# Attention in groups of four heads: stacked value products, one output transpose a batch, and modulation rows spread by DMA

## The edit

The work of attention now goes in groups of four heads. The value products of four heads go into the four groups of 32 rows of PSUM at once. The values lie in two arrays: 9 columns a head, and 25 columns a head with 16 zeros first, so that two products accumulate into the same rows and one tile holds all sixteen heads. One copy, one transpose and one normalisation a batch take the place of two. The four rows of modulation come from one product on 8 partitions, pass through a DRAM tensor and are spread to all partitions by DMA; the output bias times its gate is one of them and is added to x by GpSimd, in place of a bias matmul. The output weights are loaded again in the new order of heads. In the front the transpose of the next chunk goes ahead of the projections of this one, and the head loads of chunks 2 and 3 are issued among the first rows of maxima.

```diff
 
...
 
 
         r = Region()
-        qp, kp = (r.take(4 * TOK).rearrange("p (g t) -> p g t", g=4) for _ in range(2))
+        qp, kp = (r.take(4 * TOK).rearrange("p (c g t) -> p c g t", c=NCHUNK, g=4) for _ in range(2))
         qk_c = [[r.take(512) for _ in range(2)] for _ in range(2)]
-        v_aug = r.take(NT * H * (DH + 1)).rearrange("p (t h c) -> p t h c", t=NT, h=H)
-        prob = [r.take(512) for _ in range(4)]
-        o_sb = [r.take(512) for _ in range(2)]
+        v_hi = r.take(NT * HH * (17 + DH)).rearrange("p (t n c) -> p t n c", t=NT, n=HH)
+        v_lo = r.take(NT * HH * (DH + 1)).rearrange("p (t n c) -> p t n c", t=NT, n=HH)
+        prob = [r.take(512) for _ in range(8)]
+        o_sb = r.take(512)
         o_nat = r.take(TPB * P).rearrange("p (t e) -> p t e", t=TPB)
         oT = r.take(TPB * P)
         y_att = [r.take(TPB * P).rearrange("p (t e) -> p t e", t=TPB) for _ in range(2)]
         mx = [r.take(TPB * HH).rearrange("p (t h) -> p t h", t=TPB) for _ in range(2)]
         mx_T = [r.take(TPB * P) for _ in range(2)]
-        den = r.take(16)
-        ones_t = r.take(512)
...
-        def pe_mod_rows(pe, turn):
-
-            m = mod[0]
-            kind = ROW_KINDS[turn][0]
-            pe.wait_ge(m["col_done"], 1 if turn < 2 else 2)
-            for g in range(2):
-                n = 2 * turn + g
-                if n >= 3:
-                    pe.wait_ge(m["bc_read"], n - 2)
-                for b in range(4):
-                    mm = pe.matmul(ps[:, 3 + n % 3, b * P:(b + 1) * P],
-                                   modc[:, 0, kind, 4 * g + b:4 * g + b + 1].to_broadcast([P, P]), ident[:],
-                                   start=True, stop=True)
-                mm.then_inc(m["bc_mm"], 1)
-
...
@@ -389,49 +368,79 @@
 
             x_chunk(0)
             sp.dma_start(ct[:], ct_in).then_inc(s_in["ct"], 16)
-            sp.dma_start(wmod[:, 0], wmod_in[:, 0]).then_inc(s_in["wmod"], 16)
-            sp.dma_start(wattn[0][:], wattn0_in).then_inc(s_in["attn"], 16)
+            sp.dma_start(wmod[:, 0, 0:2, :], wmod_in[:, 0, 0:2, :]).then_inc(s_in["wmod"], 16)
+            sp.dma_start(wattn[0][:, 0:3, :], wattn0_in[:, 0:3, :]).then_inc(s_in["attn"], 16)
+            sp.dma_start(wmod[:, 0, 2:6, :], wmod_in[:, 0, 2:6, :]).then_inc(s_in["wmod_rows"], 16)
             sp.dma_start(bcol[:], bcol_in).then_inc(s_in["bias"], 16)
             x_chunk(1)
             sp.dma_start(brow[:], brow_in.unsqueeze(0).to_broadcast([P, 2, P])).then_inc(s_in["brow"], 16)
             x_chunk(2)
             x_chunk(3)
-
-        def sp_heads(sp):
-            s = l0
-            sp.wait_ge(s["ones"], 1)
-            sp.dma_start(kp[DH:P:32, :, :].rearrange("p g t -> p (g t)").rearrange("p (a n) -> p a n", n=512),
-                         ones_t[0:4, :].unsqueeze(1).to_broadcast([4, 4 * TOK // 512, 512])).then_inc(s["ones_row"], 16)
-            for c in range(NCHUNK):
-                for side, padded in ((0, qp), (1, kp)):
-                    sp.wait_ge(s["qk_sb"], 2 * c + side + 1)
-                    for r_ in range(4):
-                        sp.dma_start(padded[32 * r_:32 * r_ + DH, :, 512 * c:512 * (c + 1)],
-                                     qk_c[side][c % 2][r_:P:4, :]).then_inc(s["loaded"][c], 16)
+            sp.wait_ge(l0["ones"], 1)
+            sp.dma_start(kp[DH:P:32, :, :, :].rearrange("p c g t -> p (c g) t"),
+                         ones_t[0:4, :].unsqueeze(1).to_broadcast([4, 4 * NCHUNK, 512])).then_inc(l0["ones_row"], 16)
+
+        def sp_output_weights(sp):
+
+            for f in range(2):
+                by_head = wattn0_in[64 * f:64 * f + 64, 3, :].rearrange("(j r d) n -> j r d n", j=2, r=4)
+                for r_ in range(4):
+                    at = 64 * f + 16 * r_
+                    sp.dma_start(wattn[0][at:at + 16, 3, :], by_head[:, r_]).then_inc(s_in["wo"], 16)
+
+        def sp_heads(sp, c):
+            s = l0
+            for side, padded in ((0, qp), (1, kp)):
+                sp.wait_ge(s["qk_sb"], 2 * c + side + 1)
+                for r_ in range(4):
+                    sp.dma_start(padded[32 * r_:32 * r_ + DH, c, :, :], qk_c[side][c % 2][r_:P:4, :])\
+                      .then_inc(s["loaded"][c], 16)
 
         def sp_rows(sp, b, hf):
             s = l0
             sp.wait_ge(s["misc_read"], MISC["max", b, hf] + 1)
-            sp.dma_start(qp[DH:P:32, 2 * hf:2 * hf + 2, SEQ * b:SEQ * (b + 1)], mx_T[hf][0:HH, :])\
+            at = SEQ * (b % 2)
+            sp.dma_start(qp[DH:P:32, b // 2, 2 * hf:2 * hf + 2, at:at + SEQ], mx_T[hf][0:HH, :])\
               .then_inc(s["rows"][hf][b % 2], 16)
 
+        def sp_mod_rows_out(sp):
+            sp.wait_ge(l0["row_done"], 7)
+            sp.dma_start(mod_dram, modr[0:NB, :]).then_inc(l0["row_stored"], 16)
+
+        def sp_mod_rows_in(sp):
+            sp.wait_ge(l0["row_stored"], 16)
+            sp.dma_start(bc[:].rearrange("p b k e -> p b (k e)"),
+                         mod_dram[:, 0:4 * P].unsqueeze(0).to_broadcast([P, NB, 4 * P])).then_inc(l0["rows_in"], 16)
+            sp.wait_ge(l0["tr"], NCHUNK)
+            sp.dma_start(h[:, 0:NB, :], mod_dram[:, 4 * P:5 * P].unsqueeze(0).to_broadcast([P, NB, P]))\
+              .then_inc(l0["rows_in"], 16)
+
         def sp_attention(sp):
+            sp_heads(sp, 0)
+            sp_heads(sp, 1)
+            sp_mod_rows_out(sp)
             sp_rows(sp, 0, 0)
+            sp_heads(sp, 2)
             for b in range(NB):
                 sp_rows(sp, b, 1)
-                if b < 4:
-                    sp.dma_start(w_gu[:, 4 * b:4 * b + 4, :], wgu_in[:, 4 * b:4 * b + 4, :]).then_inc(moe["weights"], 16)
-                elif b == 4:
+                if b == 0:
+                    sp_heads(sp, 3)
+                    sp_mod_rows_in(sp)
+                    sp_output_weights(sp)
+                if 1 <= b < 5:
+                    e = slice(4 * b - 4, 4 * b)
+                    sp.dma_start(w_gu[:, e, :], wgu_in[:, e, :]).then_inc(moe["weights"], 16)
+                elif b == 5:
                     sp.dma_start(w_sh, wsh_in).then_inc(moe["weights"], 16)
                     sp.dma_start(w_router, router_in).then_inc(moe["weights"], 16)
-                elif b == 5:
+                elif b == 6:
                     sp.dma_start(w_shd, wshd_in).then_inc(moe["weights"], 16)
                     sp.dma_start(wmod[:, 1], wmod_in[:, 1]).then_inc(s_in["wmod1"], 16)
-                elif b == 6:
-                    sp.dma_start(w_dn[:, 0:8, :], wdn_in[:, 0:8, :]).then_inc(moe["weights"], 16)
                 if b + 1 < NB:
                     sp_rows(sp, b + 1, 0)
-            sp.dma_start(w_dn[:, 8:16, :], wdn_in[:, 8:16, :]).then_inc(moe["weights"], 16)
+            for n in range(2):
+                e = slice(8 * n, 8 * n + 8)
+                sp.dma_start(w_dn[:, e, :], wdn_in[:, e, :]).then_inc(moe["weights"], 16)
             sp.wait_ge(moe["zero"], 1)
             for q in range(8):
                 sp.dma_start(slot_dram[q * 512:(q + 1) * 512, :].rearrange("(p a) e -> p (a e)", p=P), zeros[:])\
@@ -443,15 +452,23 @@
         def pool_front(pool):
             s = l0
             pool.memset(ones_t, 1.0).then_inc(s["ones"], 1)
-            pool.memset(v_aug[:, :, :, DH:DH + 1], 1.0).then_inc(s["v_one"], 1)
             pool.wait_ge(s_half, 1)
             for c in range(NCHUNK):
                 pool.wait_ge(s["fold"], 7 * c + 7)
                 ts = slice(4 * c, 4 * c + 4)
                 pool.tensor_tensor(lnt[:, 7, ts], lnt[:, 6, ts], half[:, ts], op=ALU.pow).then_inc(s["root"], 1)
+            pool.memset(v_lo[:, :, :, DH:DH + 1], 1.0).then_inc(s["v_one"], 1)
+            pool.memset(v_hi[:, :, :, 16 + DH:17 + DH], 1.0).then_inc(s["v_one"], 1)
+            pool.memset(v_hi[:, :, :, 0:16], 0.0).then_inc(s["v_one"], 1)
 
         def pool_attention(pool):
             s = l0
+            pool.wait_ge(s["rows_in"], 32)
+            pool.wait_ge(s["xn"], NT)
+            for b in range(NB):
+                xs = x[:, TPB * b:TPB * (b + 1), :]
+                pool.tensor_tensor(xs, xs, h[:, b:b + 1, :].to_broadcast([P, TPB, P]), op=ALU.add).then_inc(s["biased"], 1)
+            pool.wait_ge(s["biased"], NB)
             for b in range(NB):
                 pool.wait_ge(s["misc_read"], MISC["wo", b, 0] + 1)
                 xs = x[:, TPB * b:TPB * (b + 1), :]
...
+            def mod_rows():
+
+                kind = modr[0:NB, :].rearrange("p (k e) -> p k e", k=5)
+                g, t1, t2 = kind[:, 0:4:3, :], modr_t[0][0:NB, :], modr_t[1][0:NB, :]
+                t1, t2 = (t.rearrange("p (k e) -> p k e", k=2) for t in (t1, t2))
+                dve.wait_ge(s["row_copy"], 1)
+                dve.scalar_tensor_tensor(t1, g, -1.0, g, ALU.mult, ALU.max).then_inc(s["row_done"], 1)
+                dve.tensor_scalar(t2, g, 0.0, 2.0, ALU.is_ge, ALU.mult).then_inc(s["row_done"], 1)
```

(293 more changed lines are left out.)

126 lines of the change are left out of this document (54 added, 72 removed).

## The program it belongs to

```python
# x: (8, 256, 128); c: (8, 128)
mod = (silu(L0_c) @ L0_wmod).reshape(8, 6, 1, -1)
sa, ca, ga, sb, cb, gb = (mod[:, i] for i in range(6))
ga = (2 * (ga >= 0) - 1) * maximum(abs(ga), 0.25)      # and the same for gb
h = layernorm(x) * (1 + ca) + sa

def attn(x, Wq, bq, Wk, bk, Wv, bv, Wo, bo):           # 16 heads of 8 features
    q, k, v = proj(Wq, bq), proj(Wk, bk), proj(Wv, bv) # (8, 16, 256, 8)
    p = softmax(einsum('bhsd,bhtd->bhst', q, k) / sqrt(8))
    out = einsum('bhst,bhtd->bhsd', p, v)
    return merge_heads(out) @ Wo.T + bo

x = x + ga * attn(h, ...)
h = layernorm(x) * (1 + cb) + sb                       # then experts, then the second block
x = x + gb * ffn(h, ...)
...
```

## Baseline

| what | value |
|---|---|
| time before, median of 3 | 575.07 us (575.04 to 593.49) |
| the profiled execution, its own time | 573.61 us |
| its span in the trace | 571.9 us |
| mean granted TensorE clock | 0.864 |
| TensorE busy | 438.3 us (77%) |
| VectorE busy | 303.4 us (53%) |
| ScalarE busy | 222.7 us (39%) |
| GpSimd busy | 102.6 us (18%) |

### One profiled run, no edit

One profiled execution on the slowest core, in us unless ns is written; L12 is line 12 of the kernel. 1 busy time (PEld: TensorE's weight loads), 2 busy tenths in 40 slices (PEclk: granted clock), 3 DMA queues, 4 the chain that ended last, 5 costly groups with the idle time before them and its releaser, 6 DMA issues.

```text
span 571.9 us, 11106 instructions
## 1 busy us (share of the span) xinstructions
PE 438.3 (77%) x4324; PEld 278.0 (49%) x4325; DVE 303.4 (53%) x623; ACT 222.7 (39%) x424; POOL 102.6 (18%) x117
## 2 busy tenths in 40 slices
PE   3779999999999997299498886423679973567756
PEld 2456445555555553166256665411356652335535
DVE  4435346566565611733723445855357763378871
ACT  1414245454555543132222221223435431666542
POOL 2100000000000000300171002852000113145542
PEclk9988579999999999597889997575689996589995
DMA  5451101110110150200012322100000000000000
GB/s 138 58 68 24 37 2 40 38 35 7 40 49 2 39 184 3 59 0 1 5 55 78 104 81 61 37 23 1 2 2 5 3 3 1 1 0 20 9 19 28
DMA packets 20004, 19.48 MB, mean 34 GB/s; under 512 B 2357, under 2 KB 15797, under 8 KB 19957
## 3 DMA queue, kind: packets, MB, share of 16 engines
q1 hardware_dynamic: 18932, 16.72, 11.3%
q0 software_dynamic: 1024, 2.10, 1.3%
HBM read 10.16 MB, written 6.29 MB: 29 GB/s over the span
## 4 chain that ended last, share of the span: by engine, by line
PE 61%; DVE 14%; ACT 8%; issue 7%; POOL 5%; DMA 3%; SPq 1%; DVEq 1%; ACTq 0%; POOLq 0%
PE ps L576 12%; PE ps L626 12%; PE ps L1011 5%; POOL arena L970 3%; PE ps L1156 3%; PE ps L1003 2%; PE ps L1325 2%; PE ps L568 2%; PE ps L650 2%; PE ps L265 2%; POOL lnt L316 2%; ACT arena L1419 2%; DMA arena<-arena 1%; DVE arena L1836 1%; DVE arena L1832 1%
## 5 line engine op out<-in xcount | busy, mean ns | idle before, releaser
L722 DVE TENSOR_REDUCE arena<-ps 128x2 f32<-128x512 f32 x128 | 82.7, 688 | 62.5 <-PE ps L568 62.5
L789 ACT ACTIVATE arena<-ps 128x512 f32<-128x512 f32 x128 | 69.5, 594 | 83.2 <-PE ps L576 83.2
L568 PE MATMUL ps<-arena 8*128 8x256 f32 x512 | 79.0, 426 | 4.2 <-ACT arena L559 3.2
L576 PE MATMUL ps<-arena 9*128 9x256 f32 x512 | 80.3, 423 | 0.0
L626 PE MATMUL ps<-arena 128*9 128x256 f32 x512 | 70.8, 399 | 0.0
L576 PEld LDWEIGHTS ps<-arena 9*128 9x128 f32 x512 | 49.7, 196 | 19.4 <-ACT arena L789 9.6
L568 PEld LDWEIGHTS ps<-arena 8*128 8x128 f32 x512 | 48.2, 196 | 6.6 <-ACT arena L559 3.6
L458 POOL TENSOR_TENSOR x<-x,arena 128x256 f32<-128x256 f32 x8 | 5.8, 724 | 204.7 <-DVE arena L745 204.7
L626 PEld LDWEIGHTS ps<-arena 128*9 128x9 f32 x512 | 19.8, 92 | 39.9 <-issue 25.0
L1011 PE MATMUL ps<-hT,weights 128*128 128x512 f32 (+1 forms) x64 | 35.1, 689 | 0.0
L970 POOL DMA_INDIRECT arena<-slot_results,arena x16 | 19.7, 1229 | 53.5 <-DMA slot_results<-arena 49.0
(11 more groups left out here) (248 smaller groups left out, 792.1 us busy)
## 6 DMA issues: line engine op xcount, KB each, us to landing
arena<-arena SPq DMA_DIRECT2D x32, 64.0 KB
weights<-in_wgu SPq DMA_DIRECT2D x4, 512.0 KB, 3.9
slots<-zeros SPq DMA_DIRECT2D x8, 256.0 KB, 3.6
arena<-slots SPq DMA_DIRECT2D x16, 128.0 KB, 2.2
slot_results<-arena SPq DMA_DIRECT2D x16, 128.0 KB, 1.8
x<-in_x SPq DMA_DIRECT2D x4, 256.0 KB, 4.7
weights<-in_wdn SPq DMA_DIRECT2D x2, 512.0 KB, 4.2
out<-x SPq DMA_DIRECT2D x8, 128.0 KB, 1.8
```

What stands on the lines that cost most here:

```text
L568: return pe.matmul(NAT_BANK[(2 * step + j) % 3][:, qt * SEQ:(qt + 1) * SEQ], qp[32 * r_:32 * r_ + DH, g, q0:q0 + P], kp[32 * r_:32 * r_ + ...
L576: return pe.matmul(T_BANK[(2 * step + j) % 3][:, kt * SEQ:(kt + 1) * SEQ], kp[32 * r_:32 * r_ + DH + 1, g, k0:k0 + P], qp[32 * r_:32 * r_ ...
L722: dve.tensor_reduce(by_head[:, :, r_, g2], NAT_BANK[fill % 3].rearrange("p (t k) -> p t k", t=TPB), AX_X, ALU.max).then_inc(s["nat_read"], 1)
L789: act.activation(prob[fill % 4], T_BANK[fill % 3], ACT.Exp, scale=SCALE).then_inc(s["exp"], 1)
```

## Measured

The edit cost 9.2% of the run time.

The changed kernel takes 635.34 us (624.02 to 642.22), the kernel before 575.99 us (575.04 to 593.49): slower, ratio 1.092 with a 95% interval of 1.072 to 1.112. In the later comparisons the kernel before ran between 571.6 and 618.2 us with a median of 593 to 597 us, and it took the longer the lower its mean granted clock was (0.866 at 571.6 us, 0.792 at 618.2 us); where two kernels lie close, their fastest executions are compared.

What follows compares the result with a forecast made beforehand. The prediction took TensorE to set the pace in steady attention. From 575 us it took 22 for the batches and 8 for the front, giving 545 us, 8 in 10 between 530 and 560.

Steps and rivals of the forecast that it cites:

- Four heads' value products cost what two cost: Attention, value products side by side: four heads cost about what two cost, 0.85 to 0.97 us less per group of four.
- a group of four heads at 3.6 us: Steady attention: a group of four heads takes 3.6 us instead of 4.08, as waits keep part of the gain from 3.1.
- a batch at 16.5 us: Steady attention: a batch takes 16.5 us, 3 us less, also without one output transpose and the bias matmuls, about 1 us.
- strongest way to a slower time: DMA backlog delays second batch 15 us, low clock for two batches, bank waits put a group above 4.1 us: about 590 us.
- Four score blocks in a row through three banks: Attention scores: the fourth block waits for the first of VectorE's maxima, 0.69 us each; a group put at 3.6 us.
- The broadcasts of modulation rows leave the chain: Front: broadcasts of 3.61 us and then 1.98 us each three times, 9.5 us in all, leave the chain.
- 5 to 10 us net: Front: expected saving after the broadcasts leave and the DMA stall is counted against it, 5 to 10 us less.
- The DMA backlog: Second batch's row of maxima: 2.5 MB of broadcast rows and last head loads queue ahead, a stall of about 5 us.

## Review

### Why the prediction was wrong

**The cause.** The prediction was 545 us, and the kernel took 635.3 us. The changed kernel ran its attention at a granted TensorE clock of 0.58, where the kernel before had 1.00 from 120 to 220 us, and so a batch took 27.2 us instead of 20.4 us; the last output product starts 54.3 us later, which is all of the longer span (50.4 us) and more. The clock was lost by running the value products of four heads side by side: with the products back in pairs, one pair behind each half of a group's scores, and all else of the change kept, the clock from 120 to 220 us was 1.00 and the kernel took 579.7 us. Its fastest execution, 572.1 us, equals that of the kernel before beside it, 571.6 us.

**What the clock followed.** As far as the runs tell, it was full-row work and not how busy TensorE was. The scores use 8 or 9 rows of the array; value products, transposes and the output product use all 128. Running four heads' value products side by side halves the time of full-row work between the scores. With four heads' products side by side but one key tile of them behind each half of a group's scores, TensorE was busy for 100 of 100 us at a clock of 0.50, and the kernel took 621.5 us. With one useless product of 128 rows added to that kernel ahead of each half of the scores the clock was 1.00 and the time 590.1 us; with the same product on 8 rows it was 0.50 and 671.2 us. The useless product has 16 times the cells as well as the rows, so this pair alone does not tell rows from cells. That the change keeps all value and score products and only packs them into less time speaks against the number of cells; that is an argument and not a run. Nor did every stretch of full-row work raise the clock: in the changed kernel a transpose and 16 value records ended at 98.29 us and the clock rose behind them, and the same two pieces from 108.91 to 111.25 us left it at 0.50. The exact quantity that the clock follows stays open.

The Trainium skill ("TensorE: Matmul & The Clock Gate", section "Part 1: The HAM clock gate (the "warmup" mystery)") says that the gate acts on how busy the engine has been. The runs here agree only if busy is not read as the profile's busy time, which stood at 100% at the lower clock for 100 us; the measurement decides.

**Point by point.**

- Four heads' value products cost what two cost: right. At the lower clock 16 records took 1.83 us, against 1.81 us for the 8 records of two heads before. At full clock, seen in the kernel with added work, each key tile of four heads took 0.55 us, so 1.10 us for both, where two heads had taken 0.97 us.
- The step that failed: a group of four heads at 3.6 us and a batch at 16.5 us, both figured at full clock; a batch took 27.2 us. The prediction took the full clock of the steady stretch as given, and put the lower clock only on the first batch. Its strongest way to a slower time had the clock fall for two batches after a DMA stall; in fact it was low in all eight apart from short rises, without such a stall.
- Four score blocks in a row through three banks would wait for VectorE's maxima, and 0.5 us a group was allowed for it (3.1 us made 3.6 us): the term is too small by about half, and the wait that ended last was ScalarE's exponential. In a short rise of the clock the scores of four heads took 3.22 us, or 3.07 us without the first record's share of the lower clock, against 2.14 us before: some 0.9 us more. With 1.10 us of value products that is an estimate of 4.2 us a group at full clock, where the kernel before took 4.08 us. By this estimate the products side by side would have saved nothing in this order even with the clock kept. The burst was not what cost the clock, as the kernel without it took 621.5 us at 0.50.
- The broadcasts of modulation rows leave the chain: right. The scores for the first batch's exponentials started at 47.2 instead of 53.8 us, 6.6 us earlier, where 5 to 10 us net were expected. The rest of the front was not: the broadcasts had been work on all 128 rows, and from 40 to 60 us the granted clock was 0.50 instead of 0.84. The first value product, which now stands behind the scores of eight heads and not of four, came at 58.9 instead of 59.3 us. With the pairs back, the clock rose after 100 us and not at 77.9 us, which may be why that kernel kept none of the gain; no run put the broadcasts back.
- The DMA backlog costs 5 us: too much here. TensorE's weight load waited 1.2 us for DMA ahead of the second batch's scores, and its matmul 0.3 us. This is at the lower clock, where TensorE gets there later; with one key tile's value products behind each half of the scores it stood idle 2.5 us at this place, and at full clock no run shows it.

### What to carry to other kernels

Where TensorE mixes products on few rows with products on all rows, the second kind may be what keeps its clock up; before packing them tighter, read the granted clock beside the busy time and ask how long the few-row stretches become. A sum by durations holds only at the clock at which they were read, so price the change at both levels (here 16.5 us a batch expected and 27.2 us measured). If the clock is lost, put the full-row work back as it was, or between the few-row stretches; here spreading it alone was not enough (621.5 us), and only more time in it brought the clock back. Longer bursts through as many buffers as before also cost time of their own (here some 0.9 us a group), and the idle time of a modelled engine shows only a part of it.

### What the runs showed of the hardware

- TensorE at 100% modelled busy time stayed at 1.2 GHz (granted clock 0.50) for 100 us and longer when most of that time went to 8- and 9-row products.
- 64 added products with 128 rows made a kernel faster, 590.1 against 621.5 us; with 8 rows they made it slower, 671.2 us.
- Value products of two pairs, issued pair after pair to different column groups, ran side by side: 16 records in 1.84 us at the lower clock, the time of four abreast. The order in the program did not hold them apart.
- The kernel before itself ran between 571.6 and 618.2 us. One way to such a spread is when the clock rises in the attention: by 77.9 us in the trace of the kernel before, and only after 100 us in the kernel with pairs between the score phases. That this is what sets its slower executions apart is not shown, as none of them has a trace.
